# The first attention group's load is issued by SyncE instead of ScalarE during projecting

## What was changed

The waits and the thirteen transfers are taken out of ScalarE's program and put into SyncE's, after its stores of the third batch and before those of the last.

```diff
@@ SyncE, projecting
                 with sp.Fori(0, B - 1) as b:
                     store(b)
 
+                sp.wait_ge(rows_stored, 32)
+                sp.wait_ge(consts, 5)
+                sp.wait_ge(slots["init"][0], 1)
+                for u in range(2):
+                    sp.wait_ge(stored[u], PER + 1)
+                load_ones(sp, d, slots, 0)
+                load_group(sp, d, slots, 0, 0)
                 store(B - 1)
@@ ScalarE, projecting
                 with act.Fori(0, B - 1) as b:
                     body(b)
-                act.wait_ge(rows_stored, 32)
-                for u in range(2):
-                    act.wait_ge(stored[u], PER + 1)
-                act.wait_ge(slots["init"][0], 1)
-                load_ones(act, d, slots, 0)
-                load_group(act, d, slots, 0, 0)
                 body(B - 1)
```

## The computation

```python
# attention, per batch; k_eff and v_eff are made from the weights
c_kv  = x @ W_dkv.T                                        # (B, T, 64)
q     = x @ W_dq.T @ W_uq.T                                # 16 heads of 16
attn  = softmax(mask(q @ k_eff @ c_kv.T / sqrt(16)))
y     = (attn @ c_kv) @ v_eff
x     = x + layernorm(y)                                   # its input is layernorm(x)
# experts: the best 2 of 8 for each row, h = relu(xn @ W1 + b1), out = h @ W2 + b2 + x
x     = x + layernorm(combine(top2, out))
```

## Where the time went without the edit

| what | value |
|---|---|
| median of 3 runs | 1288.51 us (1287.94 to 1291.63) |
| profiled execution, its own time | 1288.09 us |
| profiled execution, its span | 1286.4 us |
| TensorE (PE) busy | 1055.7 us, 82% |
| VectorE (DVE) busy | 824.0 us, 64% |
| ScalarE (ACT) busy | 640.9 us, 50% |
| GpSimd (POOL) busy | 587.7 us, 46% |
| mean granted TensorE clock | 0.895 |

### Profiler output for the unedited kernel

One profiled execution on the slowest core, in us unless ns is written; L12 is line 12 of the kernel. 1 busy time (PEld: TensorE's weight loads), 2 busy tenths in 40 slices (PEclk: granted clock), 3 DMA queues, 4 the chain that ended last, 5 costly groups with the idle time before them and its releaser, 6 DMA issues. The chain is left out here.

```text
span 1286.4 us, 24447 instructions
## 1 busy us (share of the span) xinstructions
PE 1055.7 (82%) x7329; PEld 807.5 (63%) x7329; DVE 824.0 (64%) x2492; ACT 640.9 (50%) x1111; POOL 587.7 (46%) x675
## 2 busy tenths in 40 slices
PE   5979999999999999998633512999999999999900
PEld 2535555555555555554223512999999999999900
DVE  5738877777777777773188521556555655565577
ACT  2640566666666666667544421445444444444533
POOL 4205466665556555556647772223223222232237
PEclk9985899999999999999855555999999999999955
DMA  4986244444454444422272235242542414321173
GB/s 137 373 298 195 94 159 158 159 158 159 162 171 169 168 167 170 167 100 103 98 251 77 74 136 180 70 145 81 185 166 59 176 49 176 137 88 49 42 269 131
DMA packets 93849, 190.03 MB, mean 148 GB/s; under 512 B 27480, under 2 KB 58600, under 8 KB 85512
## 3 DMA queue, kind: packets, MB, share of 16 engines
q1 hardware_dynamic: 82920, 163.22, 36.5%
q0 software_dynamic: 7680, 22.09, 4.9%
q10 hardware_dynamic: 3176, 3.84, 1.1%
HBM read 109.54 MB, written 79.05 MB: 147 GB/s over the span
## 5 line engine op out<-in xcount | busy, mean ns | idle before, releaser
L777 ACT ACTIVATE att_pt<-att_ps_s 128x1024 f32<-128x1024 f32 (+3 forms) x384 | 297.8, 815 | 179.8 <-PE att_ps_s L692 176.3
L804 DVE CUSTOM_DVE_ANT_0 att_ps_m<-att_ps_m,keep_future 128x384 f32<-128x384 f32 (+2 forms) x384 | 204.2, 585 | 77.4 <-PE att_ps_m L655 77.4
L1520 ACT ACTIVATE moe_hf<-moe_ps_h,moe_b 128x256 f32<-128x256 f32 x288 | 134.3, 475 | 225.2 <-PE moe_ps_h L1476 211.2
L655 PE MATMUL att_ps_m<-att_k,att_q 128*128 128x512 f32 (+3 forms) x576 | 180.0, 386 | 5.5 <-DVE att_pm L804 4.3
L813 DVE TENSOR_REDUCE att_pm<-att_ps_m 128x1 f32<-128x512 f32 x256 | 161.4, 684 | 21.4 <-PE att_ps_m L655 21.4
L600 POOL TENSOR_SCALAR_AFFINE_SELECT att_pt<-att_pt 128x512 f32<-128x512 f32 x128 | 81.7, 639 | 185.2 <-ACT att_pt L777 185.2
L692 PE MATMUL att_ps_s<-att_q,att_k 128*128 128x512 f32 (+3 forms) x576 | 155.9, 360 | 6.2 <-ACT att_pt L777 5.1
L1429 POOL DMA_INDIRECT ys<-moe_o,moe_home x72 | 73.9, 1026 | 184.4 <-DVE moe_o L1559 171.5
L692 PEld LDWEIGHTS att_ps_s<-att_q,att_k 128*128 128x128 f32 x576 | 95.2, 188 | 56.4 <-issue 28.9
L1553 DVE TENSOR_TENSOR moe_hTl<-moe_hf,moe_hTh 128x256 fp32r<-128x256 f32 x288 | 124.0, 431 | 10.0 <-DVE moe_hTh L1551 0.2
L655 PEld LDWEIGHTS att_ps_m<-att_k,att_q 128*128 128x128 f32 x576 | 99.1, 194 | 47.9 <-DVE att_pm L804 15.4
(11 more groups left out here) (197 smaller groups left out, 2507.2 us busy)
## 6 DMA issues: line engine op xcount, KB each, us to landing
att_raw<-in_w SPq DMA_DIRECT2D x16, 1024.0 KB, 5.1
ws<-att_raw_hi SPq DMA_DIRECT2D x16, 1024.0 KB, 3.9
ws<-att_raw SPq DMA_DIRECT2D x16, 1024.0 KB, 5.9
moe_rows<-xs SPq DMA_DIRECT2D x38, 258.0 KB
att_q<-qs SPq DMA_DIRECT2D x33, 256.0 KB
att_k<-ks SPq DMA_DIRECT2D x66, 128.0 KB
weights_w_0h<-ws SPq DMA_DIRECT2D x8, 1024.0 KB
weights_w_0l<-ws SPq DMA_DIRECT2D x8, 1024.0 KB
```

The source lines that it names most:

```text
L655: ins = pe.matmul(out[:, end - keys:end], qg[slot][:, h // 2, i * P:(i + 1) * P], kg[slot][:, h, k0:k0 + keys], start=not whole, stop=not ...
L777: act.activation(pt[:, blk % NPT, 2 * p:2 * p + 2, off:CH], ps_s[k % 2][:, :, off:CH], ACT.Exp, scale=HS ** -0.5).then_inc(ex_done, 1)
L804: ins = dve.tensor_tensor_reduce(part, part, future[:, CH - keys:CH], 1.0, LOWEST, ALU.add, ALU.max, pm[:, g % 2, 0, head, place:place + 1])
L1520: act.activation(hf[:, f % NHB], ps_h[f % NHB][:], ACT.Relu, bias=b1[r][:, f:f + 1]).then_inc(hf_done, 1)
```

## On the chip

The edit hardly moved the run time (-0.31%).

The kernel after the change takes 1286.30 us (median of 10 runs, 1283.42 to 1288.56), the kernel before 1290.28 us in the same comparison. The ratio is 0.9969, with a 95% interval of 0.9961 to 0.9977: 4.0 us faster, where 10 us were forecast.

The account below looks back on a forecast made before the run. ScalarE's own queue, not the data, was taken to bound the stretch between projecting's third and last batch. Removing 8.88 us of wait and 1.38 us of low clock, 10.3 us in all, gave 1278.5 us, range 1273 to 1286 us.

Parts of the forecast that it names:

- The pause and its size: Between projecting's third and last batch, issuing thirteen load transfers makes ScalarE's z eviction wait 9.94 us, not 1.06: 8.88 us gained.
- the low clock behind it: After ScalarE's pause, TensorE's lowered clock stretches z to first store from 3.70 to 5.08 us; staying high gains 1.38 us.
- SyncE catches up: In projecting's last batch, SyncE, free at about 83 us, catches up near 86; the last store leaves on time near 88.
- Behind the stage's end: Attention's start, paced by VectorE and GpSimd, only moves as a block; its slow clock may shrink or stay, uncounted.
- The rival: Load queues among SyncE's stores and lands late, attention waits, TensorE's clock stays low: near 1293 us; no separate chance given.

## Review

### Why the prediction was right about the pause and wrong about the time

**The pause and its size: right.** The forecast said that ScalarE's issues cost 8.88 us of pause and the low clock behind it another 1.38 us, 10.3 us in all (1288.51 less 10.3 is 1278.2 us; it said 1278.5). Counted from the first store of the chunk ahead of the pause, the stage's last eviction ended 30.00 us later before the change (68.47 to 98.47) and 19.26 us later after it (67.63 to 86.89): 10.74 us gained. The wait gave the 8.88 us (9.94 less 1.06), so the stretch behind it gave 1.86 us and not 1.38: from the eviction of z in the second last chunk to that in the last it is 9.95 us before and 8.10 after. With the load cut to an eighth before the change, the thirteen issues still took 10.2 us and the time stayed at 1289.59 us, so it was issuing, not bytes, that held ScalarE.

**SyncE catches up: wrong, and this is the main cause of the missing gain.** The forecast said that the five stores of the first half would need some 3 us once SyncE was free, that it would have caught up near 86 us and that the last store would go out near 88 us. SyncE was free at 81.4 us, even sooner than forecast, but the five took 4.7 us and the next five 6.4 us, and the last issue ended at 92.55 us, 5.66 us behind ScalarE's last eviction. Of the 10.74 us that ScalarE gained, SyncE gave back 4.86 us, and attention started 5.88 us sooner and not 10.3. Such stores take 0.37 us each where they come at the pace of the evictions. Here ten came in a row: 5.31 MB, 12.9 us at 413 GB/s. The first three went out in 0.47 to 0.94 us, and then an issue lasted about as long as the engines need for one store, 1.27 us for 512 KB; the ten took 11.1 us.

**What showed it.** With GpSimd issuing the load, the stores started at 75.89 us, attention started 10.17 us sooner than before the change, and the kernel took 1281.25 us (ratio 0.9934). With the same kernel and only the stores held back to 81.66 us, each store from the fourth on took 1.1 to 1.3 us to issue with no load in that queue, and 3.04 us of this gain were gone (ratio 0.9965). Two other explanations of the long issues fell. The load's own bytes were not it: with them cut to an eighth after the change, the ten stores still took 11.0 us. Nor was SyncE's queue: with ScalarE issuing the last five stores from an empty queue, they took 1.3 us each from the second on, and attention started only 0.45 us sooner. The Trainium skill, "DMA: Bandwidth & Descriptors", section "Issuing engines are not separate DMA queues", says that whichever engine issues them, transfers run on the same DMA engines, and spreading the issuing saves sequencer time only. The 1.3 us on ScalarE's queue agree. The section calls that time usually small beside the DMA itself; here the issues of a load of thirteen transfers add up to 8.8 to 10.2 us of the issuing engine, and that is what moved between the engines.

**Not settled.** With the stores held back and GpSimd issuing the load, attention still started 1.25 us sooner than in the changed kernel: 0.70 us because the stores began sooner, 0.55 us from there on. The same program varies by about as much from one execution to the next. When the load and the stores took turns on SyncE, the stores started 4.6 us sooner than in the changed kernel, but attention only 0.42 us: the engines were full at 342 to 356 GB/s in place of 413. No run tells why, and that one queue with all twenty-three transfers has a limit of its own is not ruled out.

**Behind the stage's end: left out of the sum.** The forecast held that attention would only move as a block. Of 5.88 us at its start, 4.0 us are left in the medians. In the profiled pair 1.18 us of this is lost in attention's first 60 us: from TensorE's first matmul there to the transfer of the second group's row maxima it is 61.27 us before (100.25 to 161.52) and 62.45 us after (93.53 to 155.98). TensorE's granted clock differs there. The window of the kernel before:

```profile
125.00:130.00 5.00, 4.07 (x17) 3.15 (x15) 4.44 (x20) 0.00 (x0) 0.00 (x0) 0.73 0.01 2
```

and two windows of the kernel after, in which attention begins 6.72 us earlier, so that they cover the same part of it:

```profile
120.00:125.00 5.00, 4.01 (x13) 2.76 (x12) 4.09 (x17) 0.27 (x1) 0.00 (x0) 0.50 0.01 2
125.00:130.00 5.00, 5.00 (x10) 2.39 (x9) 4.72 (x14) 0.00 (x0) 0.00 (x0) 0.50 0.23 60
```

TensorE's granted clock rose to its upper level for a while in the one and stayed at 1.2 GHz in the other. In the kernel whose last stores ScalarE issued it rose too, at 117 us, and the same distance was 60.63 us (93.81 to 154.44). But in the kernel with the load and the stores in turns it rose as well, and the distance was 62.38 us (94.19 to 156.57):

```profile
120.00:125.00 5.00, 3.22 (x18) 2.23 (x17) 4.14 (x17) 0.27 (x1) 0.00 (x0) 0.98 0.01 2
```

So the clock alone does not account for it. What does part the traces is whether TensorE waits for the second group's load. This is its wait after the change, and with GpSimd issuing the first group's load:

```profile
118.48 0.59 PE L651 MATMUL att_ps_m<-keep_future,keep_identb 128*128 128x512 bf16 x1 [0.39 <-DMA att_v<-vs]
```

```profile
115.09 0.59 PE L654 MATMUL att_ps_m<-keep_future,keep_identb 128*128 128x512 bf16 x1 [2.44 <-DMA att_v<-vs]
```

The five traces with such a wait, 0.39 to 2.44 us, have distances of 62.38 to 63.67 us; the three without have 60.63 to 61.27 us. No run changed that load or the clock alone, so neither is shown as the cause. What remains of the 1.9 us is no larger than the spread of the runs (1283.42 to 1288.56 us).

**The rival: not borne out.** The forecast's strongest way to the other side was that the load lands late among the stores, so that attention's first units and the second group's load wait. Attention's first matmul on the loaded tiles followed at once, at 94.11 us, 0.6 us behind the first matmul of the stage. Behind it TensorE waited for the second group's load once, for 0.39 us.

### What to carry to other kernels

The issue time of a transfer is a lower bound if it is read from a stretch in which the transfers come at the pace of other work: when a change delays a row of stores, count their bytes at the full rate from the moment at which the first can leave, not their number at the unloaded issue time. Before moving issues from a busy engine to one that "only stores", ask whether that engine then becomes the last into the next barrier; an engine with nothing left to do in the stage, here GpSimd, is the better home. And reordering one queue was not the same as relieving it here: with the load and the stores in turns the twenty-three issues still took 20.0 us.

### What the runs showed of the hardware

- An issue's length in the profile is not a constant of the instruction. The same 512 KB store took 0.37 us where five came in about 8 us, although the DMA engines' share was 1.0 there (398 to 405 GB/s), and mostly 1.1 to 1.3 us once several had been issued back to back, on SyncE's queue and on ScalarE's. The Trainium skill, "Perfetto Trace Analysis", section "DMA Instruction — HWDGE (DVE, Sync)", says that the span in the profile holds the wait for the descriptor generator and the generating, not the moving of the data, and that an engine can begin to move before all descriptors are there. The 0.37 us rows agree, as those stores landed 3.9 to 4.6 us after their issue. In the 1.2 us rows the issue lasts about as long as the engines need to move one store (1.27 us at 413 GB/s), so there its length follows the moving.
- Cutting nine of thirteen transfers to an eighth of their bytes did not shorten their issuing: 9.97 us against 8.81 and 9.86 us on SyncE, 10.2 us against 9.9 us on ScalarE.
- GpSimd issued the same thirteen transfers in 7.6 us (67.88 to 75.52).
- With the load's transfers among the stores the DMA engines showed a share of 1.0 at 342 to 356 GB/s, with stores alone the same share at 406 to 413 GB/s.
